# Attention weights of a graph layer by multiply-and-sum on VectorE, with new engine sequences

## The diff under test

- `Wv` is loaded untransposed, and the two halves of `aw` and `bv` are loaded into every partition (384 KB more into SBUF). Four `tensor_tensor_reduce` steps on VectorE multiply the rows of `Wv` (128x256) with each half of `aw` and sum them; a fifth (128x512) makes the constant. The products go into two buffers that are free by then.
- The TensorE step `att_w` and its bank are gone, and so is the small sum on VectorE in the step `bias`.
- The sequences of all four compute engines, and the banks, are new. The last pair's two graphs are finished in the other order.

```diff
-LAST_GRAPHS = (0, 1)
+LAST_GRAPHS = (1, 0)
...
             sp.dma_start(flat(att_stage, whole), rows_of("att_w")).then_inc(att_landed, DMA_INC)
+            sp.dma_start(att_vec_rows[:].rearrange("p a o -> p (a o)"), rows_of("bias_att")).then_inc(att_landed, DMA_INC)
...
             def attention_hi(_):
-                act.wait_ge(mm["att_w"], 1)
-                nc.scalar.activation(w_att[0], view("att_w", 0, fc, 2), ACT.Copy).then_inc(att_hi, 1)
+                act.wait_ge(att_summed, 2)
+                nc.scalar.activation(w_att[0], att_sums[:], ACT.Copy).then_inc(att_hi, 1)
...
+            def attention_sums(_):
+                dve.wait_ge(small_landed, DMA_INC * SMALL_LOADS)
+                dve.wait_ge(att_landed, DMA_INC * 2)
+                for c in range(fc):
+                    for side in range(2):
+                        last = nc.vector.tensor_tensor_reduce(att_terms[c][:, side, :], att_stage[:, c, :],
+                                                              att_vec_rows[:, side, :], 1.0, 0.0, ALU.mult, ALU.add,
+                                                              att_sums[:, c, side:side + 1])
+                last.then_inc(att_summed, 1)
+                dve.wait_ge(att_summed, 1)
+                nc.vector.tensor_tensor_reduce(att_terms[0], att_vec_rows[:, 0:2, :],
+                                               att_vec_rows[:, 2:3, :].to_broadcast([P, 2, feat]), 1.0, 0.0,
+                                               ALU.mult, ALU.add, att_share[:]).then_inc(att_summed, 1)
...
             def diffusion_bias(_):
-                dve.wait_ge(small_landed, DMA_INC * SMALL_LOADS)
-                nc.vector.tensor_tensor_reduce(att_terms[:], att_b_cols.unsqueeze(2).to_broadcast([P, fc, 2]),
-                                               att_vec_cols, -2.0, 0.0, ALU.mult, ALU.add,
-                                               att_share[:]).then_inc(bias_made, 1)
...
-            def attention_weights(_):
-
-                free_bank("att_w", 0)
-                pe.wait_ge(small_landed, DMA_INC * SMALL_LOADS)
-                pe.wait_ge(att_landed, DMA_INC)
-                v = view("att_w", 0, fc, 2)
-                for o in range(fc):
-                    for c in range(fc):
-                        nc.tensor.matmul(v[:, o, :], att_stage[:, c, o * P:(o + 1) * P], att_vec_cols[:, c, :],
-                                         start=c == 0, stop=c == fc - 1)
-                pe.wait_ge(bias_made, 1)
-                nc.tensor.matmul(bank_of("att_w", 0)[:, 2 * fc:2 * fc + 1], att_share[:].to_broadcast([P, P]),
-                                 minus_half[:, 0:1], start=True, stop=True).then_inc(mm["att_w"], 1)
```

The end of TensorE's list, and the part of VectorE's list with the new step, before and after:

```diff
-    diffuse0/5 diff_z/6 hop_b/5.6 diffuse1/5 hop_z/7.5 trans/7.4 hop_a/6.3 hop_b/6.2 diff_z/7 diffuse1/6 diffuse0/6
-    hop_a/7.6 hop_b/7.0 diffuse0/7 diffuse1/7
+    trans/7.1 diff_z/6 hop_z/7.4 diff_z/7 diffuse1/6 hop_a/6.5 diffuse0/6 hop_b/7.7 diffuse1/7 hop_a/7.4 diffuse0/7
...
-    turn0/7 stats1/4 quotient/1 turn1/3 split/3 sage_y/6 prob_col/1 stats1/5 moments1/4 sage_y/7 split/4 bias/0
+    moments2/0 stats1/4 turn1/3 logit_row/1 moments1/4 sage_y/6 att_sums/0 near1/0 quotient/1 split/5 adj_k/2 turn0/7
...
-    diff_z/6 diffuse1/6 diff_z/7 diffuse0/6 diffuse0/7 diffuse1/7 y0/7 y1/7
+    diffuse1/5 diffuse0/5 diff_z/6 diffuse1/6 diff_z/7 diffuse0/6 diffuse1/7 y1/7 diffuse0/7 y0/7
```

More of the change, by code:

```diff
@@ L38 @@
 TENSOR = """
[L39 to L58, removed]
@@ L59 @@
-    diffuse1/4 turn3/7.0 diffuse0/4 hop_z/6.1 diff_z/5 trans/6.7 diff_y1/7.4 diff_y0/7.0 hop_a/5.3 att_rows/7.5
-    diffuse0/5 diff_z/6 hop_b/5.6 diffuse1/5 hop_z/7.5 trans/7.4 hop_a/6.3 hop_b/6.2 diff_z/7 diffuse1/6 diffuse0/6
-    hop_a/7.6 hop_b/7.0 diffuse0/7 diffuse1/7
+    turn_first/0.6 turn_first/1.7 sage_y/0.1 node_deg/0.5 node_deg/1.2 sage0/0.3 self0/0.5 turn0/1.7 self1/0.6
+    sage1/0.0 sage_y/1.1 self0/1.5 turn0/2.4 self1/1.2 sage0/1 sage1/1 sage_y/2.6 turn0/3.7 self0/2.3 self1/2.4
@@ new lines @@
+    turn1/0.0 sage_y/3.2 sage0/2 self0/3.1 turn0/4.0 qkv1/0.6 qkv0/0.5 sage1/2 self1/3.2 sage1/3 sage0/3 turn0/5.0
+    turn1/1.4 adj_k/0.7 sage_y/4.5 logit_row/0.2 sage_y/5.7 qkv1/1.3 self0/4.1 qkv0/1.6 turn0/6.4 self1/4.7 sage1/4
+    self1/5.5 prob_col/0.3 sage1/5 sage0/4 turn1/2.6 adj_k/1.2 turn1/3.4 sage_y/6.0 logit_row/1.5 self0/5.7 sage0/5
+    self1/6.2 qkv0/2.1 qkv1/2.3 near1/0.6 qkv0/3.1 turn0/7.4 self0/6.3 adj_k/2.6 qkv1/3.0 hid1/0.1 prob_col/1.4
+    adj_k/3.5 sage1/6 sage0/6 turn1/4.4 sage_y/7.6 logit_row/2.7 self0/7.3 near2/0.1 qkv0/4.5 qkv1/4.4 sage0/7
@@ new lines @@
+    prob_col/2.6 self1/7.1 sage1/7 turn1/5.7 near1/1.5 adj_k/4.0 hid2/0.6 qkv0/5.7 qkv1/5.1 hid1/1.2 supp3/0.1
+    near1/2.5 turn1/6.0 adj_k/5.4 near2/1.7 gcn1/0.4 gcn0/0.3 logit_row/3.6 hid1/2.1 hid2/1.6 qkv1/6.5 prob_col/3.3
+    qkv0/6.0 turn1/7.2 near1/3.1 near2/2.7 supp3/1.6 hid1/3.4 hid2/2.5 adj_k/6.7 gcn0/1.2 qkv1/7.1 gcn1/1.0 qkv0/7.3
+    near1/4.4 turn3/0.2 near2/3.0 adj_k/7.3 supp3/2.7 logit_row/4.1 hid1/4.5 diff_y0/0.6 prob_col/4.0 hid2/3.4
+    gcn1/2.2 near1/5.3 gcn0/2.7 near2/4.5 turn3/1.0 diff_y1/0.1 hid1/5.3 att_rows/0.6 diff_y0/1.4 supp3/3.0 hid2/4.2
@@ new lines @@
+    near1/6.3 diff_y1/1.5 gcn0/3.0 near2/5.6 trans/0.7 hop_z/0.1 gcn1/3.3 hid1/6.6 supp3/4.2 turn3/2.0 diff_z/0
+    hop_a/0.6 near1/7.7 hop_b/0.2 diffuse1/0 att_rows/1.1 diffuse0/0 diff_y1/2.3 gcn1/4.2 hop_z/1.5 diff_y0/2.0
+    gcn0/4.1 hid2/5.6 turn3/3.1 trans/1.4 att_rows/2.3 hid1/7.2 near2/6.7 diff_z/1 supp3/5.0 hid2/6.4 hop_b/1.7
+    near2/7.2 diff_y0/3.6 gcn1/5.5 supp3/6.0 gcn0/5.5 hop_a/1.3 diffuse1/1 diffuse0/1 diff_y1/3.4 turn3/4.2 gcn0/6.5
+    att_rows/3.7 hid2/7.1 trans/2.3 hop_z/2.5 hop_a/2.3 diff_z/2 diff_y1/4.4 gcn1/6.2 supp3/7.0 diff_y0/4.7 hop_b/2.5
@@ new lines @@
+    diffuse1/2 diffuse0/2 att_rows/4.4 trans/3.2 hop_z/3.1 turn3/5.0 gcn1/7.5 diff_z/3 gcn0/7.2 hop_b/3.6 diff_y1/5.3
+    diffuse1/3 diff_y0/5.7 hop_a/3.4 trans/4.0 att_rows/5.1 turn3/6.6 diffuse0/3 hop_z/4.2 diff_z/4 diff_y0/6.5
+    diff_y1/6.0 hop_b/4.3 att_rows/6.6 hop_a/4.2 trans/5.1 diffuse1/4 turn3/7.7 diffuse0/4 hop_z/5.4 diff_z/5
+    diff_y1/7.1 diff_y0/7.7 hop_z/6.5 att_rows/7.0 hop_b/5.3 diffuse1/5 trans/6.4 hop_b/6.6 hop_a/5.2 diffuse0/5
+    trans/7.1 diff_z/6 hop_z/7.4 diff_z/7 diffuse1/6 hop_a/6.5 diffuse0/6 hop_b/7.7 diffuse1/7 hop_a/7.4 diffuse0/7
@@ L62 @@
 """.split()
 SCALAR = """
[L64 to L78, removed]
@@ L79 @@
-    trans/4 att_rows/5 exponent/5 diff_z/4 diff_y0/6 transition/5 scale3/7 att_rows/6 trans/5 exponent/6 diff_y1/6
-    turn3/7 transition/6 diff_z/5 trans/6 diff_y0/7 att_rows/7 exponent/7 diff_y1/7 transition/7 diff_z/6 trans/7
-    diff_z/7
+    turn_first/0 split/0 turn_first/1 adj_hi/0 sage_y/0 adj_hi/1 self0/0 turn0/1 self1/0 adj_hi/2 sage0/0 split/1
+    sage1/0 scale0/2 sage_y/1 turn0/2 adj_hi/3 split/2 scale0/3 sage0/1 turn0/3 sage1/1 sage_y/2 turn1/0 scale0/4
+    sage0/2 sage_y/3 split/3 turn0/4 scale0/5 qkv0/0 adj_hi/4 qkv1/0 sage1/2 sage1/3 turn0/5 sage0/3 turn1/1 split/4
@@ new lines @@
+    adj_hi/5 sage_y/4 sage_y/5 scale0/6 adj_hi/6 qkv1/1 softmax/0 qkv0/1 turn0/6 sage1/4 sage0/4 sage1/5 turn1/2
+    split/5 turn1/3 scale0/7 split/6 sage_y/6 scale2/0 qkv0/2 softmax/1 qkv1/2 near1/0 sage0/5 turn0/7 qkv0/3 qkv1/3
+    sage0/6 adj_hi/7 hid1/0 sage1/6 turn1/4 softmax/2 sage_y/7 near2/0 qkv0/4 scale2/1 qkv1/4 sage0/7 turn1/5 sage1/7
+    near1/1 hid2/0 hid2_hi/0 qkv1/5 split/7 scale2/2 qkv0/5 supp3/0 hid1/1 near1/2 scale2/3 near2/1 softmax/3 turn1/6
+    hid2/1 hid2_hi/1 hid1/2 split/8 near1/3 qkv1/6 near2/2 supp3/1 qkv0/6 turn1/7 scale3/0 hid2/2 scale2/4 hid2_hi/2
@@ new lines @@
+    hid1/3 qkv1/7 qkv0/7 split_att/0 near1/4 scale2/5 near2/3 turn3/0 supp3/2 softmax/4 scale3/1 hid1/4 hid2/3 near1/5
+    hid2_hi/3 near2/4 diff_y0/0 turn3/1 scale2/6 att_rows/0 exponent/0 diff_y1/0 supp3/3 transition/0 diff_y0/1 hid1/5
+    near1/6 hid2/4 near2/5 trans/0 hid2_hi/4 scale2/7 scale3/2 supp3/4 turn3/2 diff_y1/1 diff_z/0 diff_y1/2 att_rows/1
+    exponent/1 hid1/6 scale3/3 near1/7 transition/1 hid2/5 trans/1 hid2_hi/5 diff_y0/2 turn3/3 near2/6 diff_z/1
+    att_rows/2 supp3/5 hid1/7 hid2/6 hid2_hi/6 near2/7 exponent/2 supp3/6 scale3/4 turn3/4 transition/2 att_rows/3
@@ L82 @@
+    diff_y1/3 trans/2 exponent/3 diff_y0/3 hid2/7 hid2_hi/7 diff_z/2 diff_y1/4 transition/3 scale3/5 supp3/7 trans/3
+    att_rows/4 exponent/4 turn3/5 diff_y0/4 diff_z/3 scale3/6 transition/4 trans/4 diff_y1/5 turn3/6 att_rows/5
+    diff_y0/5 exponent/5 diff_z/4 transition/5 diff_y0/6 scale3/7 att_rows/6 diff_y1/6 trans/5 exponent/6 turn3/7
+    diff_z/5 diff_y0/7 transition/6 att_rows/7 diff_y1/7 exponent/7 trans/6 transition/7 trans/7 diff_z/6 diff_z/7
 """.split()
 VECTOR = """
-    first_stats/0 first_moments/0 first_var/0 first_scale/0 first_stats/1 first_moments/1 first_scale/1 first_var/1
@@ L85 @@
-    split/0 first_stats/2 first_stats/3 first_moments/2 first_moments/3 first_var/2 degree_inv/0 first_var/3
```

(77 more changed lines are left out.)

22 lines of the change are left out of this document (6 added, 16 removed).

## The computation

```python
def _L3_gnn_ref(X, A, Wv, bv, aw, ab, Wk, bk):
    d = Wv.shape[1]                      # 256
    Xw = X @ Wv + bv
    sj = Xw @ aw[:d, 0]
    si = Xw @ aw[d:, 0]
    e = jax.nn.leaky_relu(sj[:, None, :] + si[:, :, None] + ab[0], negative_slope=0.2)
    alpha_matrix = A * jnp.exp(e)
    transition = alpha_matrix / (jnp.sum(alpha_matrix, axis=-1, keepdims=True) + 1e-12)
    ...
```

## Baseline

| what | value |
|---|---|
| time, median of 3 (lowest to highest) | 180.0 us (179.63 to 181.35) |
| time of the profiled execution | 179.72 us |
| its span, slowest core (of 176.9 to 177.9 us) | 177.9 us |
| busy: PE, DVE, ACT, POOL | 172.1, 136.5, 118.5, 88.0 us |
| chain that ended last | PE 90%, DMA 4%, DVE 1%, POOL 1%, issue 1%, SPq 1% |
| granted TensorE clock | 0.996 to 1.0 on all cores |

### Its profile

How to read it: one execution, slowest core, us unless ns; L and a number is a source line. 1 busy time by engine, 2 the same in 40 slices (tenths; PEclk the granted TensorE clock), 3 DMA queues, 4 the chain that set the end, 5 groups by cost and what they waited for, 6 DMA issues and landing times.

```text
span 177.9 us, 4171 instructions; the slowest of 8 cores (176.9 to 177.9 us)
## 1 busy us (share of the span) xinstructions
PE 172.1 (97%) x1371; PEld 168.7 (95%) x1371; DVE 136.5 (77%) x458; ACT 118.5 (67%) x277; POOL 88.0 (49%) x162
## 2 busy tenths in 40 slices
...
GB/s 137 233 279 299 229 305 233 10 0 0 0 0 6 0 0 4 0 2 4 0 0 6 0 0 4 0 0 63 0 6 0 2 2 1 120 0 44 78 59 118
DMA packets 5636, 9.96 MB, mean 56 GB/s; under 512 B 752, under 2 KB 2416, under 8 KB 5616
## 3 DMA queue, kind: packets, MB, share of 16 engines
...
## 4 chain that ended last, share of the span: by engine, by line
PE 90%; DMA 4%; DVE 1%; POOL 1%; issue 1%; SPq 1%; ACT 0%; DVEq 0%; POOLq 0%
PE bank L1018 23%; PE bank L1019 23%; PE bank L1020 23%; PE bank L1232 8%; PE bank L1036 6%; DMA given<-in_packed_dram 4%; PE bank L1244 2%; PE bank L1290 1%; PE bank L1268 1%; POOL rstd L433 1%; PE bank L1073 0%; PE bank L1099 0%; PE bank L1079 0%; PE bank L1279 0%; DVE stats L747 0%
## 5 line engine op out<-in xcount | busy, mean ns | idle before, releaser
L406 POOL TENSOR_SCALAR var_eps<-mean_var 128x2 f32<-128x2 f32 x30 | 7.2, 239 | 61.4 <-DVE mean_var L740 60.7
L1018 PE MATMUL bank<-w_hop_lo,hT_hi_s 128*128 128x256 f32 (+1 forms) x96 | 27.8, 289 | 0.0
L1020 PE MATMUL bank<-w_hop_hi,hT_hi_s 128*128 128x256 f32 (+1 forms) x96 | 26.9, 280 | 0.0
L1019 PE MATMUL bank<-w_hop_hi,hT_lo_s 128*128 128x256 f32 (+1 forms) x96 | 26.9, 280 | 0.0
L732 DVE BATCH_NORM_STATS2 stats<-given 128x6 f32<-128x256 f32 x60 | 22.3, 412 | 0.4
L412 POOL TENSOR_TENSOR rstd<-var_eps,minus_half 128x2 f32<-128x2 f32 x30 | 21.8, 727 | 0.7
L545 ACT ACTIVATE z_s<-given,shift,rstd 128x256 f32<-128x256 f32 x32 | 17.4, 597 | 1.5 <-POOL shift L426 1.4
L1018 PEld LDWEIGHTS bank<-w_hop_lo,hT_hi_s 128*128 128x128 f32 x96 | 18.1, 189 | 0.0
L1019 PEld LDWEIGHTS bank<-w_hop_hi,hT_lo_s 128*128 128x128 f32 x96 | 18.1, 189 | 0.0
L1020 PEld LDWEIGHTS bank<-w_hop_hi,hT_hi_s 128*128 128x128 f32 x96 | 18.0, 188 | 0.0
L829 DVE SCALAR_TENSOR_TENSOR hT_lo_s<-bank,hT_hi_s 128x512 fp32r<-128x512 f32 x16 | 10.9, 684 | 5.2 <-ACT hT_hi_s L514 5.1
...
## 6 DMA issues: line engine op xcount, KB each, us to landing
...
```

The costliest lines, as they stand in the source:

```text
L1018: nc.tensor.matmul(out_ap, lh, rl, start=start, stop=False, skip_group_check=True)
L1019: nc.tensor.matmul(out_ap, ll, rh, start=False, stop=False, skip_group_check=True)
L1020: return nc.tensor.matmul(out_ap, lh, rh, start=False, stop=stop, skip_group_check=True)
```

## On the chip

The kernel now needs 1.0% less time.

The changed kernel takes 177.72 us (median of 6 runs, 177.55 to 179.67), the kernel before in the same runs 179.81 us. The ratio is 0.9895, with a 95% interval of 0.9852 to 0.9937: the change makes the kernel faster by 1.9 us by this ratio, with 1.1 to 2.7 us in the interval. In two of the six executions of the changed kernel one core took about 2 us longer than the others, and the time with it: 179.3 and 179.67 us, against 177.55 to 177.75 us in the other four (the kernel before: 181.03 and 181.35 us, against 179.36 to 180.0 us), so a median also depends on how many such executions it has.

What follows compares the result with a forecast made beforehand. The prediction took TensorE to bound the kernel, so time follows its summed work plus a head waiting for first loads and the tail: 180.0 - 1.0 (matmuls) - 0.4 (tail) = 178.6 us, range 177.3 to 180.4 us.

Steps and rivals of the forecast that it cites:

- The removed matmuls: On TensorE, 54.26 to 55.29 us: dropping the ten small attention-weight matmuls frees 1.03 us, taken off as 1.0 us.
- That this time lies on the path: On TensorE, busy 30.00 of 30.00 us between 20 and 50 us: all 1.03 us of the removed matmuls shortens the kernel.
- The tail: Behind the last matmuls: one half is floored and added while TensorE still works on the other, saving about 0.4 us.
- The five steps on VectorE: Added multiply-and-sum steps, about 20 to 50 us: four of 0.5 to 0.65 us, one of 0.8 to 1.2, 3 us or so.
- That the new sequences hide them: About 20 to 50 us: the new sequences should hide most of the VectorE steps' time; nothing was added to the sum.
- The strongest way to a slower result: VectorE has no room, its next releases come 3 us late, TensorE waits for all: 181.6 us; slower by over 1%, 0.11.
- a gain of 1%: Whole kernel: chance 0.32 of faster by over 1%, against 0.57 for within 1% and 0.11 for slower by over 1%.

## Afterwards

### Why the prediction was right, and where its sizes were off

The main cause of the faster kernel is that ten small matmuls are gone from TensorE, which is busy without a gap from 20 us to the last matmul: 1.1 of the 1.9 us. With ten matmuls of the same shapes put back on TensorE in the changed kernel, its stretch from the first three-part product (the first matmul on the high and low halves of a weight, near 17 us) to the last matmul grew from 154.68 to 155.77 us, where the kernel before has 155.83 us. The new sequences are needed to collect this: with the five sums on VectorE and the old sequences the kernel took 183.00 us, 1.2% more than the kernel before in the same runs, and with the sums at two other places in the old sequences 181.35 and 181.74 us, the same as the kernel before within the interval (181.31 us).

- **The removed matmuls, 1.0 us.** Right, and a little small. The distance from the first of them to the start of the next ordinary matmul was read as 1.03 us; put back, they cost 1.09 us, and the whole stretch is 1.15 us shorter. The last 0.06 us weren't traced to a cause.
- **That this time lies on the path.** Right for the changed kernel, and only with its sequences. With the old ones and the sums made later, TensorE was 1.07 us ahead once the matmuls were gone, and lost all of it again near 59 us: 0.76 us to the layer norm of pair 1, which before had been ready 0.18 us ahead of TensorE, and 0.33 us just before that. In the changed kernel that layer norm is ready 1.01 us ahead. A TensorE that is busy without a gap doesn't show how near the next wait is.
- **The tail, one add taken out from behind the last matmuls, 0.4 us.** The number came true, 3.88 to 3.46 us, but in part by luck. The last add ends only 0.14 us sooner after the last matmul's start, and not a whole add sooner. Another 0.15 us is that the first half's output is sent sooner, which the forecast didn't have, and 0.13 us lie behind the last output's issue, without a cause seen. With the old order of the two halves put back the tail was 3.75 us, so the order is worth 0.29 us.
- **The five steps on VectorE, 3 us.** Too large: four took 0.40 to 0.41 us each and the fifth 0.69 us, 2.2 us in all with the read-outs. Doubling the time with the width was the fault: 0.29 us at 128 wide, 0.40 us at 256 and 0.69 us at 512.
- **That the new sequences hide them.** Right: TensorE has no wait there, and VectorE idles for 0.58 us right behind them. But a second such row of five sums doesn't fit. With the sums made twice TensorE waited 1.89 us, about 1.1 us of it because a GpSimd addition held up one of the sums, and the kernel took 181.70 us.
- **The strongest way to a slower result, 181.6 us, by VectorE having no room.** It described the old sequences and not the new ones. With the old ones the five sums in a row made TensorE wait 1.70 us at 47 us, and the time of 183.00 us is 2.0 us over the kernel before in the same runs.
- **What the sum left out.** The head, the stretch from the first product of pair 1 to the first three-part product. In the new order of ScalarE's list a VectorE step with two SBUF operands no longer starts just ahead of a two-column GpSimd product; the product takes 0.20 us and not 0.54 us, and TensorE's wait of 0.27 us for what it releases is gone. The head is 0.31 us shorter. With both ends put back to the old order it was 5.25 us instead of 4.88 us, and six of the eight cores had the long product again; two had a short one and a long head all the same, so other delays act there too.

1.15, 0.42 and 0.31 us are 1.88 us; the forecast was 1.4 us. The missing half microsecond is the head (0.31 us), the matmuls and their surroundings (0.15 us) and the tail (0.02 us). The measured time of 177.72 us lies near the lower end of the range of 177.3 to 180.4 us. The ratio of 0.9895 is just beyond a gain of 1%, where the forecast had put 0.32, and its interval of 0.9852 to 0.9937 lies on both sides of that line.
